# The last stage's fraction moved to GpSimd and its rows to VectorE; in the expert stage, rows loaded ahead of weights and one inverse root for two

## The diff under test

In the last stage, GpSimd subtracts the rounded turns (`fraction`), VectorE writes the normalised rows from PSUM with a mean and a factor (`rows`, with no shift from GpSimd any more), and VectorE's rounding and its input normalisation are written as `scalar_tensor_tensor`, with a full tile `magic` and a broadcast factor as the second tensor. In the expert stage, the first two loads of rows are issued ahead of most constants and weights, one power over 128x8 gives both factors of a chunk, and the late scatters are cut as 4 ahead of the first root and then 10 a chunk.

```diff
             # expert stage, SyncE
+            sp.dma_start(ident[:], ident_in).then_inc(loaded, 16)
+            sp.wait_ge(placed[0], 16 * TILES)
+            sp.dma_start(xs[0][:], x_v[0]).then_inc(xs_in[0], 16)
             sp.dma_start(gamma[:], ln_g).then_inc(loaded, 16)
             sp.dma_start(beta[:], ln_b).then_inc(loaded, 16)
-            sp.dma_start(ident[:], ident_in).then_inc(loaded, 16)
+            sp.dma_start(xs[1][:], x_v[1]).then_inc(xs_in[1], 16)
             weights(0, 0)
+            for u in range(2, U):
+                sp.dma_start(xs[u][:], x_v[u]).then_inc(xs_in[u], 16)
             weights(1, 1)
-            sp.wait_ge(placed[0], 16 * TILES)
-            for u in range(U):
-                sp.dma_start(xs[u][:], x_v[u]).then_inc(xs_in[u], 16)
...
             # expert stage, GpSimd
             def factors(c, k):
                 pool.wait_ge(stats, c + 1)
-                nc.gpsimd.tensor_tensor(comb[k][:], vb[:], neg_half[:], ALU.pow).then_inc(comb_ready, 1)
-                nc.gpsimd.tensor_tensor(rstd[k][:], va[:], neg_half[:], ALU.pow).then_inc(rstd_ready, 1)
+                nc.gpsimd.tensor_tensor(factor[k][:], var[:], neg_half[:], ALU.pow).then_inc(factors_ready, 1)
...
-            SHARE = TILES // EARLY_CHUNKS
-            late(0, 2 * SHARE)
+            FIRST, SHARE = 4, TILES // (2 * (EARLY_CHUNKS - 2))
+            sent = FIRST
+            late(0, FIRST)
             factors(0, 0)
             factors(1, 1)
             for c in range(U * TURNS):
-                many = SHARE // 2 if c < EARLY_CHUNKS - 2 else 0
                 if c:
                     factor_of_output(c - 1)
-                late(SHARE * (c + 2), many)
+                many = min(SHARE, TILES - sent) if c < EARLY_CHUNKS - 2 else 0
+                late(sent, many)
+                sent += many
                 if c + 2 < U * TURNS:
                     factors(c + 2, (c + 2) % U)
-                late(SHARE * (c + 2) + many, many)
+                many = min(SHARE, TILES - sent) if c < EARLY_CHUNKS - 2 else 0
+                late(sent, many)
+                sent += many
...
             # last stage, GpSimd
+            def fraction(c, f):
+                pool.wait_ge(near_ready, NF * c + f + 1)
+                if not (isinstance(c, int) and NF * c + f < 2):
+                    pool.wait_ge(sin_ready, NF * c + f - 1)
+                nc.gpsimd.tensor_tensor(frac[f % 2][:], turns[f][:], near[f % 2][:], ALU.subtract).then_inc(frac_ready, 1)
...
-                nc.gpsimd.tensor_tensor(rstd2[k][:], ve2[:], neg_half[:], ALU.pow).then_inc(rstd2_step, 1)
-                pool.wait_ge(rstd2_step, 2 * c + 1)
-                nc.gpsimd.tensor_tensor(shift2[k][:], nm2[:], rstd2[k][:], ALU.mult).then_inc(rstd2_step, 1)
+                nc.gpsimd.tensor_tensor(rstd2[k][:], ve2[:], neg_half[:], ALU.pow).then_inc(rstd2_ready, 1)
...
             def one(c, turn, k, before, left):
-                if before >= 1:
-                    scaling(c - 1, 1 - k)
-                if before >= 2:
-                    sums(c - 2, k, turn - 1 if before >= 2 * U else None)
+                for f in range(NF):
+                    fraction(c, f)
+                    if f == 2 and before >= 2:
+                        sums(c - 2, k, turn - 1 if before >= 2 * U else None)
+                    if f == NF - 1 and before >= 1:
+                        scaling(c - 1, 1 - k)
...
             # last stage, ScalarE: rows leaves its list (it stood after f == 1)
-                for t in range(NT):
-                    ins = nc.scalar.activation(yn[k][:, t, :], y_ps[k][:, t * C:(t + 1) * C], ACT.Identity,
-                                               bias=shift2[k][:, t:t + 1], scale=rstd2[k][:, t:t + 1])
...
             # last stage, VectorE
-                    ins = nc.vector.tensor_scalar(zz[k][:, t, :], x[:, n, :], mean[:, bass.ds(n, 1)],
-                                                  rstd[:, bass.ds(n, 1)], ALU.subtract, ALU.mult)
+                    ins = nc.vector.scalar_tensor_tensor(zz[k][:, t, :], x[:, n, :], mean[:, bass.ds(n, 1)],
+                                                         rstd[:, bass.ds(n, 1)].to_broadcast([128, C]),
+                                                         ALU.subtract, ALU.mult)
...
-            def fraction(c, f):
-                k = f % 2
+            def rows(c, k):
+                dve.wait_ge(rstd2_ready, c + 1)
+                if not (isinstance(c, int) and c < U):
+                    dve.wait_ge(x_ready, c - 1)
+                for t in range(NT):
+                    ins = nc.vector.tensor_scalar(yn[k][:, t, :], y_ps[k][:, t * C:(t + 1) * C], mv2[:, t, 0:1],
+                                                  rstd2[k][:, t:t + 1], ALU.subtract, ALU.mult)
+                ins.then_inc(yn_ready, 1)
+
+            def rounded(c, f):
                 dve.wait_ge(turns_ready, NF * c + f + 1)
-                nc.vector.tensor_scalar(near[k][:], turns[f][:], MAGIC, MAGIC, ALU.add,
-                                        ALU.subtract).then_inc(near_ready, 1)
-                dve.wait_ge(near_ready, NF * c + f + 1)
-                nc.vector.tensor_tensor(frac[k][:], turns[f][:], near[k][:], ALU.subtract).then_inc(frac_ready, 1)
+                if not (isinstance(c, int) and NF * c + f < 2):
+                    dve.wait_ge(frac_ready, NF * c + f - 1)
+                nc.vector.scalar_tensor_tensor(near[f % 2][:], turns[f][:], MAGIC, magic[:], ALU.add,
+                                               ALU.subtract).then_inc(near_ready, 1)
...
                 for f in range(NF):
-                    fraction(c, f)
+                    rounded(c, f)
                     if f >= 1:
                         combine(c, f - 1)
                     elif before >= 1:
                         combine(c - 1, NF - 1)
-                    if f == 1 and left > U:
+                    if f == 1 and before >= 2:
+                        rows(c - 2, k)
+                    if f == 2 and left > U:
                         normalised(c + U, k)
                     if f == NF - 1 and before >= 1:
                         statistics(c - 1, 1 - k)
```

More of the change, by code:

```diff
@@ L1067, in expert_ffn @@
         st = [sb(f"st_{k}", [128, NT, 6]) for k in range(2)]
[L1068 to L1072, removed]
+        factor = [sb(f"factor_{k}", [128, 2, NT]) for k in range(U)]
+        var = sb("var", [128, 2, NT])
+        neg_half = sb("neg_half", [128, 2, NT])
         zz = [sb(f"zz_{k}", [128, NT, C]) for k in range(2)]
@@ L1096, in expert_ffn @@
         stats = sem("stats")
-        rstd_ready = sem("rstd_ready")
-        comb_ready = sem("comb_ready")
+        factors_ready = sem("factors_ready")
         zz_ready = sem("zz_ready")
@@ L1173, in factors @@
                 pool.wait_ge(stats, c + 1)
-                nc.gpsimd.tensor_tensor(comb[k][:], vb[:], neg_half[:], ALU.pow).then_inc(comb_ready, 1)
-                nc.gpsimd.tensor_tensor(rstd[k][:], va[:], neg_half[:], ALU.pow).then_inc(rstd_ready, 1)
+                nc.gpsimd.tensor_tensor(factor[k][:], var[:], neg_half[:], ALU.pow).then_inc(factors_ready, 1)
             def factor_of_output(c):
                 pool.wait_ge(var2_ready, c + 1)
-                nc.gpsimd.tensor_tensor(rstd2[:], ve2[:], neg_half[:], ALU.pow).then_inc(rstd2_ready, 1)
+                nc.gpsimd.tensor_tensor(rstd2[:], ve2[:], neg_half[:, 0, :], ALU.pow).then_inc(rstd2_ready, 1)
             def late(first, many):
@@ L1192, in _ @@
             for c in range(U * TURNS):
-                many = SHARE // 2 if c < EARLY_CHUNKS - 2 else 0
                 if c:
                     factor_of_output(c - 1)
-                late(SHARE * (c + 2), many)
+                many = min(SHARE, TILES - sent) if c < EARLY_CHUNKS - 2 else 0
+                late(sent, many)
+                sent += many
                 if c + 2 < U * TURNS:
                     factors(c + 2, (c + 2) % U)
-                late(SHARE * (c + 2) + many, many)
+                many = min(SHARE, TILES - sent) if c < EARLY_CHUNKS - 2 else 0
+                late(sent, many)
+                sent += many
+                assert c < EARLY_CHUNKS - 3 or sent == TILES
             factor_of_output(U * TURNS - 1)
@@ L1246, in statistics @@
                 if not (isinstance(c, int) and c == 0):
-                    dve.wait_ge(rstd_ready, c)
-                nc.vector.tensor_scalar(va[:], mv[k][:, :, 1], 1e-5, None, ALU.add).then_inc(stat_step, 1)
+                    dve.wait_ge(factors_ready, c)
+                nc.vector.tensor_scalar(var[:, 0, :], mv[k][:, :, 1], 1e-5, None, ALU.add).then_inc(stat_step, 1)
                 dve.wait_ge(stat_step, 3 * c + 3)
-                nc.vector.scalar_tensor_tensor(vb[:], va[:], 1e-5, mv[k][:, :, 1], ALU.mult, ALU.add).then_inc(stats, 1)
+                nc.vector.scalar_tensor_tensor(var[:, 1, :], var[:, 0, :], 1e-5, mv[k][:, :, 1], ALU.mult,
```

(48 more changed lines are left out.)

## The computation

```python
x = x + _layernorm(_L0_attn_ref(_layernorm(x), w_qkv, w_out))
x = x + _layernorm(_L0_ffn_ref(_layernorm(x), centroids, ln_g, ln_b, w1, b1, w2, b2))    # expert stage
x = x + _layernorm(_L1_attn_ref(_layernorm(x), Wqkv, bqkv, Wout, bout))
x = x + _layernorm(_L1_ffn_ref(_layernorm(x), W1, b1, phases, real, imag, W2, b2))       # last stage

# expert stage: 8192 tokens in 8 experts of 1024; the tokens' order comes from the routing before it
routed = feat[sort_by_expert].reshape(E, C, D)
h = layer_norm(routed, ln_g, ln_b)
h = gelu(einsum('ecd,edf->ecf', h, w1) + b1[:, None, :])
out = routed + einsum('ecf,efd->ecd', h, w2) + b2[:, None, :]

# last stage: hidden size 512
hidden = x @ W1 + b1
imag = w_imag * sin(theta + hidden * 0.1)
q = hidden + (cos(theta) * w_real + sin(theta) * w_imag) * imag * 0.1
y = relu(q) @ W2 + b2
```

## Baseline

| What | Value |
|---|---|
| median of 3 runs | 2601.36 us (2594.63 to 2608.89) |
| the profiled execution | 2602.01 us, span 2600.0 us |
| busy share of the span: PE, DVE, ACT, POOL | 79%, 77%, 60%, 49% |
| expert stage: first constant load issued | 1291.74 us |
| expert stage: the loads of the first rows issued, first statistics on them | 1297.11 us, 1301.94 us |
| expert stage: last statistics | 1486.19 us |
| last stage: first load issued | 2416.06 us |
| last stage, PE over 2440 to 2450 us | 9.85 us busy, 49 matmuls |
| last stage: rounding, 128x512, mean; one that is not held up | 598 ns; 0.42 us |
| last stage: combining (from PSUM), 128x512, mean | 741 ns |
| last stage: four tiles of `e_zz_` | 1.11 us |
| GpSimd, 128x4: power; product | 1.02 to 1.06 us; 224 ns |

### One profiled run, no edit

How to read it: one execution, slowest core, us unless ns; L and a number is a source line. 1 busy time by engine, 2 the same in 40 slices (tenths; PEclk the granted TensorE clock), 3 DMA queues, 4 the chain that set the end, 5 groups by cost and what they waited for, 6 DMA issues and landing times. The chain is left out here.

```text
span 2600.0 us, 73382 instructions
## 1 busy us (share of the span) xinstructions
PE 2047.1 (79%) x26748; PEld 1197.2 (46%) x26748; DVE 1991.2 (77%) x5359; ACT 1553.2 (60%) x2872; POOL 1285.2 (49%) x1131
## 2 busy tenths in 40 slices
PE   5999999999999996411167828889898989887687
PEld 3777777777777775300023312333233323322454
DVE  4787777777778775787646727999899889996798
ACT  4766666666666662000033417888788878886687
POOL 5776667767777661005476367534333433321122
PEclk8999999999999997555578968999999999999899
DMA  4333333333333330001122233321222112210001
GB/s 115 85 84 75 79 82 86 77 84 80 80 77 92 74 74 14 0 0 38 52 76 94 70 64 64 54 33 26 33 35 35 26 27 38 39 26 1 18 24 33
DMA packets 105843, 140.62 MB, mean 54 GB/s; under 512 B 24949, under 2 KB 80149, under 8 KB 105238
## 3 DMA queue, kind: packets, MB, share of 16 engines
q1 hardware_dynamic: 99350, 123.37, 21.9%
q0 software_dynamic: 6144, 12.60, 1.7%
HBM read 26.55 MB, written 16.78 MB: 17 GB/s over the span
## 5 line engine op out<-in xcount | busy, mean ns | idle before, releaser
L1839 DVE TENSOR_REDUCE d_nmax_<-d_s_ 128x2 bf16<-128x1024 f32 x512 | 613.1, 1221 | 82.8 <-PE d_s_ L2001 81.2
L1750 ACT ACTIVATE d_pT_<-d_t_ 128x512 f32<-128x512 f32 x1024 | 558.1, 601 | 121.0 <-PE d_t_ L2013 112.6
L282 POOL TENSOR_TENSOR a_other<-a_other,a_rope 128x512 f32<-128x512 f32 x256 | 323.3, 1284 | 284.3 <-DMA a_other<-a_raw 284.1
L2026 PE MATMUL d_o_<-d_pT_,d_v_ 128*32 128x256 f32 x4096 | 318.0, 394 | 0.2 <-ACT d_pT_ L1750 0.2
L350 ACT ACTIVATE a_pT<-a_t 64x384 f32<-64x384 f32 x512 | 248.4, 485 | 24.7 <-PE a_t L605 14.3
L2013 PE MATMUL d_t_<-d_qs_,d_ks_ 49*128 49x512 bf16 x1024 | 203.0, 393 | 51.9 <-ACT d_pT_ L1750 42.4
L2001 PE MATMUL d_s_<-d_ks_,d_qs_ 48*128 48x512 bf16 x1024 | 201.2, 389 | 21.4 <-DVE d_nmax_ L1839 15.3
L313 ACT COPY a_v<-a_proj 128x512 f32<-128x512 f32 x128 | 75.1, 587 | 233.5 <-PE a_proj L515 233.5
L1206 ACT ACTIVATE c_hT_<-c_in_,c_beta_,c_gamma_ 128x512 f32<-128x512 f32 x16 | 12.4, 777 | 285.3 <-PE c_in_ L1326 285.3
L2013 PEld LDWEIGHTS d_t_<-d_qs_,d_ks_ 49*128 49x128 bf16 x1024 | 49.5, 93 | 273.1 <-ACT d_pT_ L1750 210.0
L2026 PEld LDWEIGHTS d_o_<-d_pT_,d_v_ 128*32 128x32 f32 x4096 | 87.9, 109 | 175.2 <-ACT d_pT_ L1750 99.6
(11 more groups left out here) (268 smaller groups left out, 4889.0 us busy)
## 6 DMA issues: line engine op xcount, KB each, us to landing
a_other<-a_raw SPq DMA_DIRECT2D x512, 128.0 KB, 2.4
d_qs_<-d_part_ SPq DMA_DIRECT2D x192, 64.0 KB
d_ks_<-d_part_ SPq DMA_DIRECT2D x192, 64.0 KB
a_xpre<-x SPq DMA_DIRECT2D x16, 256.0 KB, 3.6
a_xres<-x SPq DMA_DIRECT2D x16, 256.0 KB, 3.3
c_w_<-e_w SPq DMA_DIRECT2D x16, 256.0 KB, 3.3
c_xs_<-sorted_x SPq DMA_DIRECT2D x16, 256.0 KB, 2.7
sorted_x<-c_xs_ SPq DMA_DIRECT2D x16, 256.0 KB, 2.0
```

Of the source, the lines that this page charges most:

```text
L282: nc.gpsimd.tensor_tensor(other[s % 2][:, side, :], other[s % 2][:, side, :], rope[:, 1, :], ALU.mult).then_inc(rope2_done, 1)
L1750: nc.scalar.activation(pT[kt][pair][:, a, :], t_bank(j, turn)[:], ACT.Exp).then_inc(t_read, 1)
L1839: nc.vector.reduce_max(out, s_bank(unit, e)[:], AX_X, negate=True).then_inc(s_read, 1)
L2026: ins = nc.tensor.matmul(o_ps[HC * i:HC * (i + 1), cols], v[e.k][:, kt, g * GH + i, :], pT[kt][i // 2][:, i % 2, cols], start=(kt, half) = ...
```

## Measured

Slower: a run takes 0.74% more time than it did.

The changed kernel took 2623.75 us (median of 17 runs, 2611.47 to 2635.25) and the kernel before 2602.65 us (17 runs beside them, 2581.24 to 2617.24). The ratio is 1.0074, with a 95% interval of 1.0054 to 1.0094: slower by about 19 us (the two medians differ by 21.1 us). The profiled execution of the changed kernel took 2619.82 us, with a span of 2618.0 us.

What follows compares the result with a forecast made beforehand. VectorE was taken to bound each last-stage chunk before, TensorE after. From 2601.4 us, 10.5 us over 14 full chunks, 0.5 us at the tail and 4.5 us in the expert stage come off: 2586 us, range 2572 to 2598 us.

Steps and rivals of the forecast that it cites:

- One rounding a chunk that waits out GpSimd's sum (1.48 us where 0.42 is usual) gives back 1.06 us: Last stage, VectorE: one rounding a chunk no longer waits for GpSimd's sum, 1.06 us saved a chunk.
- the 0.65 us set for the roundings: Last stage, VectorE: four two-tensor roundings cost about 0.65 us in place of 0.46, 0.8 us a chunk.
- VectorE as the bound before, and then TensorE at 9.25 us a chunk: Last stage: VectorE, two chunks at about 10.46 us each, falls near 8.85; TensorE's 46 matmuls become the floor, about 9.25.
- Waits of 0.45 us a chunk for the fraction's way through GpSimd: Last stage: GpSimd's pass between rounding and sine, behind sum and power, allowed 0.45 us of waits; chunk 9.7 us.
- a gain of 0.5 us at the tail: End of the last stage: 0.5 us saved beyond the 10.5 us over 14 full chunks.
- Rows at about 1.1 us a chunk on VectorE: Last stage: the rows add about 1.1 us to VectorE, while ScalarE loses 1.49 us of rows.
- The strongest way to a loss: Last stage: longer GpSimd path and rows meeting its passes add 1.6 us a chunk; 10.9 us a chunk, 2604 us whole.
- The expert stage, 4.5 us: Expert stage: first root some 13 us sooner, most lost to scatters and GpSimd's wait for chunk 0's output; 4.5 us kept.
- the price by the column (1.85): Expert stage: one 128x8 power on GpSimd costs 1.85 us, leaving a gain of 2.5 us.
- one price for all (1.1): Expert stage: one 128x8 power on GpSimd costs 1.1 us, giving a gain of 6 us.

## Looking back

### Why the prediction was wrong

The forecast was 2586 us, 15 us faster; the kernel came out about 19 us slower.

**The main cause.** The change puts four more GpSimd passes of 1.27 us over 128x512 into each chunk of the last stage, beside a rounding and an input normalisation on VectorE that read two tensors from SBUF. Such an instruction and a GpSimd pass over 128x512 hold each other up: whichever starts second waits for the other. With the second tensor of both moved to PSUM and nothing else in the chunks touched, the last stage took 174.3 us instead of 199.5, and the whole 2597.78 us instead of 2623.75. These 25.2 us are more than the 23.9 us that the stage lost to the kernel before (175.6 us). Most of it stands in the input normalisation: its 64 tiles were busy 38.3 us in place of 17.8, and the 64 roundings 50.7 in place of 43.9. The new form is not to blame for that: with the input normalisation in its old form, one tensor and two scalars for each partition, its four tiles still took 2.61 us for 1.11 and the stage 197.7 us. The Trainium skill has this in "SBUF — State Buffer", section "Who interferes with whom": a VectorE instruction with two SBUF inputs contends with a GpSimd instruction that reads SBUF, and the one that comes second waits the other out. The trace agrees where GpSimd's pass is one over 128x512: a rounding that starts inside it takes 1.40 us for 0.69 and ends 0.54 us after it. A power over 128x4 behind a rounding takes 1.53 us for 1.02, and either keeps its usual time once the second tensor is in PSUM. It does not agree for a power that comes first: the 13 roundings that start inside one took 0.68 to 0.73 us.

**The step that failed** is "One rounding a chunk that waits out GpSimd's sum (1.48 us where 0.42 is usual) gives back 1.06 us", with the 0.65 us set for the roundings, and beside it a term that the sum lacks: the input normalisation was put at no change. The hold-up was seen in the profile before, and taken for a matter of the old one-tensor rounding alone; the new form was priced as free of it, and no instruction was charged for the new passes. Free of hold-ups the rounding and the input normalisation keep VectorE busy 43.9 + 17.8 = 61.7 us in all; they took 50.7 + 38.3 = 89 us. GpSimd was busy 14.54 us of 21 in place of 5.12, and 9 of the 64 roundings and 26 of the 64 tiles were held up, where before it was 13 roundings and no tile. The 1.06 us was also the largest of those 13 hold-ups (their mean is 0.87 us), and a rounding in the new form takes 0.68 us with no pass in its way, not 0.65.

**VectorE as the bound before, and then TensorE at 9.25 us a chunk.** The floor was right as a floor: with both second tensors in PSUM and GpSimd's fraction cut to half its columns, a chunk took 9.53 us and TensorE was busy 19.37 of 20 us. The changed kernel never came near it, at 12.10 us.

**Waits of 0.45 us a chunk for the fraction's way through GpSimd.** Undersized. With both second tensors in PSUM, and so without hold-ups, a chunk took 10.07 us, not 9.7, so the waits are about 0.8 us (10.07 less the floor of 9.25). The stage would have gained some 1.4 us, not 11. The first twelve distances between chunks gave 3.4 us together, but from the statistics of the 13th chunk to the end the kernel took 34.2 us in place of 32.5, where the forecast had a gain of 0.5 us at the tail. Most of the waits are this way's own: with passes of 0.73 us in place of 1.27 a chunk fell to 9.53 us.

**Rows at about 1.1 us a chunk on VectorE.** Nearly right: 1.28 us from the first of them to the next instruction. The fear that they would meet GpSimd's passes as the rounding did was empty: the only tensor that they read lies in PSUM, and all 64 took 397 to 410 ns.

**The strongest way to a loss** named waits on GpSimd's list and hold-ups of the rows, 1.6 us a chunk and 2604 us in all (its own terms, 2601.4 + 6 - 4.5, make 2603). A chunk did come out 2.4 us above the forecast, but by other instructions than the rows.

**The expert stage, 4.5 us.** Right in mechanism, and in size as far as the traces tell: 3.8 us in this pair, and 2.0 to 6.5 us over the seven traces with the changed stage against the one before. The first inverse root started 14.5 us sooner counted from the first score copy, and as forecast most of that was lost again: at the root behind the last scatter 3.5 to 5.0 us were left. With the expert stage's change alone the kernel took 2599.11 us against 2603.92, ratio 0.9981 with an interval of 0.9952 to 1.0009, which does not exclude no gain at all. A power over 128x8 took 1.67 us, nearer to the price by the column (1.85) than to one price for all (1.1).

### What to carry to other kernels

Before an elementwise pass goes to GpSimd, list what VectorE reads at the same time: every instruction with two tensors in SBUF, and the float32 `tensor_scalar` forms from SBUF to SBUF that ran here, can meet it, and whichever comes second waits for what is left of the other (up to 1.06 us here, under a pass of 1.27). Where a second operand is a constant or a small factor, a free PSUM bank takes it out of the way at the same price per instruction. Hold-ups are to be removed together: with the second tensor of the input normalisation alone in PSUM the stage gained 8.9 us and the roundings were held up more (60.7 us busy for 50.7), with that of the rounding alone it gained 4.9, and with both 25.2.

### What the runs showed of the hardware

- A `scalar_tensor_tensor` whose second tensor is one column broadcast from PSUM cost as much as one with the tensor in SBUF: 680 to 685 ns over 128x512, and 1.12 us for four 128x128 tiles.
- `tensor_scalar` with two per-partition scalars from SBUF to SBUF was held up by GpSimd's passes over 128x512 like the two-tensor form (2.61 us for 1.11 in four tiles), the same instruction with its input in PSUM not at all (397 to 410 ns in all 64).
- GpSimd's power over 128x4 was held up by a rounding that reads two tensors from SBUF (1.39 to 1.53 us for 1.02), but held up none itself: the 13 roundings that started inside one took 0.68 to 0.73 us.
- GpSimd's power took 1.02 us over 128x4 and 1.67 us over 128x8, 0.16 us for each further column; its subtraction 0.73 us over 128x256 and 1.27 us over 128x512.
- The first stage, up to the first score copy, varied from 1012.7 to 1033.3 us between executions of the same code, 20.6 us, more than the 15 us that the change was to gain.
